# Weighting the input of the third dense layer, multiplying by the adjacency first, and storing a token's two rows side by side

### What is the reference?

```python
def _L0_ffn_ref(features, ...):                      # layer 3 of the kernel: dense over 6 experts
    rh = relu(features @ router_w1 + router_b1)
    top_w, top_i = top_k(softmax(rh @ router_w2 + router_b2), 2)
    routing_weights = softmax(top_w)
    h1 = relu(einsum('bsd,edh->bseh', features, expert_w1) + expert_b1)
    h2 = relu(einsum('bseh,ehf->bsef', h1, expert_w2) + expert_b2)
    expert_out = einsum('bsef,efo->bseo', h2, expert_w3) + expert_b3
    return sum(take_along(expert_out, top_i) * routing_weights)

def _L1_gnn_ref(x, adj, ...):
    h = relu(einsum('ts,bsh->bth', adj, x @ Wg0 + bg0))
    h = relu(einsum('ts,bsh->bth', adj, h @ Wg1 + bg1))
    ...                                              # four LSTMs over windows of 1 to 4 steps

def _L1_ffn_ref(x, ...):
    shared = gelu(x @ W1s + b1s) @ W2s + b2s
    topw, topi = top_k(softmax(x @ Wr), 2)           # 2 of 8 experts, 128 -> 512 -> 128 each
    return shared + sum over the two of weight * (gelu(x @ W1p[e] + b1p[e]) @ W2p[e] + b2p[e])

x = x + _L0_gnn_ref(layernorm(x), ...)
x = x + _L0_ffn_ref(layernorm(x), ...)
x = x + _L1_gnn_ref(layernorm(x), adj, ...)
x = x + _L1_ffn_ref(layernorm(x), ...)
```

### What was edited?

Dense FFN: the routing weights are turned with TensorE and kept in a DRAM scratch; for each group and expert a DMA reads a row of 512 weights and spreads it over the 128 partitions. The second layer's result plus its bias is multiplied by that row, then split by a ReLU on ScalarE and a subtraction on VectorE; layer 3 is then a `product` that accumulates over the six experts in one PSUM bank, with one more matmul for the biases. ScalarE copies the sum out, TensorE turns it back, and VectorE adds it to X once for each group. The subtractions that split layer 1's input and output go to GpSimd. Filling `rows_scratch` moves from this stage to the graph network's. Graph network: the adjacency is applied to the untransposed group, Wg0 then by a `product`, with a new copy and subtraction to split its input; the bias row is adj times bg0, made once; every PSUM tile has two banks, and the pipeline is 7 groups deep in place of 5. Rows of `outs_scratch`: a token's two rows are neighbours, and the tokens of one partition follow each other. The last stage reads both rows with one DMA, and ScalarE weights the second.

```diff
...
+        mask_dram = nc.dram_tensor("mask_scratch", (G, E0, NB, P), F32, kind="Internal").ap()
...
-        ffn0_sb = take(FFN0_COLS)
...
+        RELU, MIXED, MASKS = 2, 2, 3
+        work = take(RELU + MIXED + MASKS, W)
+        raw0 = work.rearrange("p a b -> p (a b)")[:, 0:3 * E0 * D]
...
+            mask_turned, mask_kept = sem("d_mask_turned"), sem("d_mask_kept")
+
+            @block.tensor
+            def _(pe):
+                for e in range(E0):
+                    last = nc.tensor.transpose(banks[e // 4][:, (e % 4) * P:(e % 4 + 1) * P], mask0[:, :, e], ident)
+                last.then_inc(mask_turned, 1)
+
+            @block.scalar
+            def _(act):
+                act.wait_ge(mask_turned, 1)
+                nc.scalar.copy(maskT[:, 0:4, :], banks[0][:, :].rearrange("p (a b) -> p a b", b=P))\
+                    .then_inc(mask_kept, 1)
+
...
+            @block.sync
+            def _(sp):
+                sp.wait_ge(mask_kept, 2)
+                for b in range(NB):
+                    sp.dma_start(mask_dram[:, :, b, :], maskT[b:B:NB, :, :]).then_inc(s_mask, 16)
+                sp.wait_ge(s_mask, 16 * NB)
...
+        h1 = work[:, 0:RELU, :]
+        mixed = work[:, RELU:RELU + MIXED, :]
+        masks = work[:, RELU + MIXED:RELU + MIXED + MASKS, :]
...
             def _(sp):
-
-                with sp.Fori(0, BLOCKS) as j:
-                    sp.dma_start(rows_dram.rearrange("(n q p) c -> p n q c", p=P, q=NQ)[:, bass.ds(j, 1)],
-                                 fill[:, :, :]).then_inc(s_fill, 16)
+                sp.wait_ge(w_low, 1)
+                with sp.Fori(0, G // 2) as it:
+                    for u in range(2):
+                        g = it * 2 + u
+                        sp.wait_ge(ys_low.sem, ys_low.done(g))
+                        sp.dma_start(Y[0:E0, cols(g)].rearrange("e (o c) -> e o c", o=1),
+                                     mask_dram.rearrange("g e q p -> e g (q p)")[:, bass.ds(g, 1), :])\
+                            .then_inc(rows_loaded[u], 16)
+                        for e in range(E0):
+                            i = (u * E0 + e) % MASKS
+                            sp.wait_ge(mixed_ready.sem, mixed_ready.done(g * E0 + (e - MASKS)))
+                            sp.dma_start(masks[:, i:i + 1, :],
+                                         mask_dram.rearrange("g e q p -> g (e q p)")
+                                         [bass.ds(g, 1), e * W:(e + 1) * W]
+                                         .unsqueeze(0).broadcast_to([P, 1, W]))\
+                                .then_inc(mask_loaded[i], 16)
 
...
                 def layer2(g, v, e):
                     n = g * E0 + e
                     pe.wait_ge(h1_low.sem, h1_low.done(n))
-                    pe.wait_ge(h2_ready.sem, h2_ready.done(n - 2))
-                    w = slice((E0 + e) * D, (E0 + e + 1) * D)
-                    product(psH2[e % 2][:, :], w12[:, 0, w], w12[:, 1, w], h1s[e % 3][0], h1s[e % 3][1], True, True)\
+                    pe.wait_ge(mixed_ready.sem, mixed_ready.done(n - 2))
+                    w = layer(1, e)
+                    product(psH2[e % 2][:, :], w123[:, 0, w], w123[:, 1, w], h1s[e % 3][0], h1s[e % 3][1], True, True)\
                         .then_inc(h2_done.sem, 1)
 
                 def layer3(g, v, e):
                     n = g * E0 + e
-                    pe.wait_ge(h2_ready.sem, h2_ready.done(n))
-                    pe.wait_ge(o_used.sem, o_used.done(n - 2))
+                    if e == 0:
+                        pe.wait_ge(o_kept.sem, o_kept.done(g - 2))
+                    pe.wait_ge(h2_low.sem, h2_low.done(n))
+                    w = layer(2, e)
+                    product(psO[v][:, :], w123[:, 0, w], w123[:, 1, w], h2s[e % 2][0], h2s[e % 2][1], e == 0, False)\
+                        .then_inc(l3_done.sem, 1)
+
+                def biases3(t, g, v):
+
+                    pe.wait_ge(rows_loaded[v], t.it * 16 + 16 if t.u else t.it * 16)
+                    nc.tensor.matmul(psO[v][:, :], b3rows[0:E0, :], Y[0:E0, cols(g)], start=False, stop=True)\
+                        .then_inc(o_done.sem, 1)
+
+                def turn_back(g, v):
+                    pe.wait_ge(o_kept.sem, o_kept.done(g))
+                    pe.wait_ge(y_added.sem, y_added.done(g - 1))
                     for b in range(NB):
-                        last = nc.tensor.matmul(psO[e % 2][:, b * D:(b + 1) * D], h2[:, e % 2, b * P:(b + 1) * P],
-                                                w3of[2][e], start=True, stop=True)
-                    last.then_inc(o_done.sem, 1)
-
-                def turn_weights(g, v):
-
-                    pe.wait_ge(mk_ready.sem, mk_ready.done(g))
-                    pe.wait_ge(bias_used.sem, bias_used.done(g - 1))
-                    for b in range(NB):
-                        last = nc.tensor.transpose(psM[0:E0, b * P:(b + 1) * P], mk[:, v, b * E0:(b + 1) * E0], ident)
-                    last.then_inc(mt_done.sem, 1)
-
-                def biases3(g, v):
-
-                    pe.wait_ge(mkT_ready.sem, mkT_ready.done(g))
-                    for b in range(NB):
-                        last = nc.tensor.matmul(psM[:, b * D:(b + 1) * D], mkT[0:E0, v, b * P:(b + 1) * P],
-                                                b3rows[0:E0, :], start=True, stop=True)
-                    last.then_inc(bias_done.sem, 1)
+                        last = nc.tensor.transpose(psY[:, b * D:(b + 1) * D], oT[:, b * P:(b + 1) * P], ident)
+                    last.then_inc(y_done.sem, 1)
...
                             layer1(*t.group(d), ee)
-                        d, ee = ahead(e, -1)
+                        d, ee = ahead(e, -2)
                         if t.has(d):
                             layer3(*t.group(d), ee)
-                        if e == 1 and t.has(1):
-                            turn_weights(*t.group(1))
-                        if e == 3 and t.has(1):
-                            biases3(*t.group(1))
+                        if e == 1 and t.has(-1):
+                            biases3(t, *t.group(-1))
+                        if e == 3 and t.has(-1):
+                            turn_back(*t.group(-1))
 
...
+                def high2(g, v, e):
                     n = g * E0 + e
-                    act.wait_ge(h2_done.sem, h2_done.done(n))
-                    act.wait_ge(o_done.sem, o_done.done(n - 2))
-                    nc.scalar.activation(h2[:, e % 2, :], psH2[e % 2][:, :], ACT.Relu, bias=b12[1][e])\
-                        .then_inc(h2_ready.sem, 1)
+                    act.wait_ge(mixed_ready.sem, mixed_ready.done(n))
+                    act.wait_ge(l3_done.sem, l3_done.done(n - 2))
+                    nc.scalar.activation(h2s[e % 2][0], mixed[:, e % 2, :], ACT.Relu).then_inc(h2_high.sem, 1)
 
...
+                def keep_out(g, v):
+                    act.wait_ge(o_done.sem, o_done.done(g))
+                    act.wait_ge(y_done.sem, y_done.done(g - 1))
+                    nc.scalar.copy(oT, psO[v][:, :]).then_inc(o_kept.sem, 1)
+
                 def body(t):
                     for e in range(E0):
-                        if t.has(0):
-                            relu2(*t.group(0), e)
+                        d, ee = ahead(e, -1)
+                        if t.has(d):
+                            high2(*t.group(d), ee)
                         if e == 0 and t.has(1):
                             high_y(*t.group(1))
                         d, ee = ahead(e, 3)
                         if t.has(d):
                             relu1(*t.group(d), ee)
                             high1(*t.group(d), ee)
-                        if e == 2 and t.has(1):
-                            g, v = t.group(1)
-                            act.wait_ge(mt_done.sem, mt_done.done(g))
-                            act.wait_ge(bias_done.sem, bias_done.done(g - 2))
-                            nc.scalar.copy(mkT[0:E0, v, :], psM[0:E0, :]).then_inc(mkT_ready.sem, 1)
+                        if e == 2 and t.has(-1):
+                            keep_out(*t.group(-1))
...
-                                        ALU.subtract).then_inc(w_low, 1)
+            @block.gpsimd
+            def _(pool):
+                ys_low.open(pool)
+                h1_low.open(pool)
+
+                def low_y(g, v):
+                    pool.wait_ge(ys_high.sem, ys_high.done(g))
+                    nc.gpsimd.tensor_tensor(ys[v][1], Y[:, cols(g)], ys[v][0].bitcast(F32), ALU.subtract)\
+                        .then_inc(ys_low.sem, 1)
 
                 def low1(g, v, e):
                     n = g * E0 + e
-                    dve.wait_ge(h1_high.sem, h1_high.done(n))
-                    nc.vector.tensor_tensor(h1s[e % 3][1], h1[:, e % 2, :], h1s[e % 3][0].bitcast(F32), ALU.subtract)\
+                    pool.wait_ge(h1_high.sem, h1_high.done(n))
+                    nc.gpsimd.tensor_tensor(h1s[e % 3][1], h1[:, e % 2, :], h1s[e % 3][0].bitcast(F32), ALU.subtract)\
```

(290 more changed lines are left out.)

89 lines of the change are left out of this document (34 added, 55 removed).

### What does the profiler show before the change?

The page is one execution under the profiler, slowest core; times in us unless marked ns, Lnnn a source line. Parts: engine busy times, 40 slices in busy tenths (PEclk is TensorE's granted clock), DMA queues, the critical chain, the costliest instruction groups (busy, mean ns, idle before and its releaser), DMA issues. The chain is left out here.

```text
span 2847.5 us, 52537 instructions
## 1 busy us (share of the span) xinstructions
PE 2368.5 (83%) x13188; PEld 1954.8 (69%) x13188; DVE 2164.7 (76%) x5293; ACT 1700.3 (60%) x2826; POOL 612.7 (22%) x600
## 2 busy tenths in 40 slices
PE   3997986999999999789898996827777799999950
PEld 3995953888888889567797773315565577777740
DVE  7666965778788865777787889776665699999969
ACT  1551333888888734778787873403333488888840
POOL 0000000000000000000000002217777456666640
PEclk7997997999999999999999995858888899999975
DMA  3000000910000000000000001001111122222239
GB/s 138 0 0 0 0 18 21 226 28 0 0 0 0 0 30 0 0 0 0 1 0 1 0 1 38 29 13 52 50 49 50 45 79 80 78 81 81 77 89 313
DMA packets 135205, 118.83 MB, mean 42 GB/s; under 512 B 13040, under 2 KB 119664, under 8 KB 133872
## 3 DMA queue, kind: packets, MB, share of 16 engines
q1 hardware_dynamic: 113136, 73.60, 10.1%
q0 software_dynamic: 17408, 36.21, 3.8%
q10 hardware_dynamic: 4608, 8.39, 0.8%
HBM read 54.12 MB, written 64.03 MB: 41 GB/s over the span
## 5 line engine op out<-in xcount | busy, mean ns | idle before, releaser
L251 PE MATMUL bank<-t 128*128 128x512 f32 (+1 forms) x2008 | 833.3, 415 | 82.4 <-DVE t L1410 70.7
L252 PE MATMUL bank<-t 128*128 128x512 f32 (+1 forms) x2008 | 784.0, 390 | 0.0
L253 PE MATMUL bank<-t 128*128 128x512 f32 (+1 forms) x2008 | 783.1, 390 | 0.0
L251 PEld LDWEIGHTS bank<-t 128*128 128x128 f32 x2008 | 391.9, 195 | 191.8 <-issue 67.8
L253 PEld LDWEIGHTS bank<-t 128*128 128x128 f32 x2008 | 390.2, 194 | 77.2
L252 PEld LDWEIGHTS bank<-t 128*128 128x128 f32 x2008 | 392.3, 195 | 54.5
L1377 ACT ACTIVATE t<-bank,t 128x512 f32<-128x512 f32 (+1 forms) x504 | 295.3, 640 | 89.2 <-PE bank L253 66.0
L1979 POOL DMA_INDIRECT outs_scratch<-t x288 | 297.1, 1031 | 212.2 <-DMA outs_scratch<-t 103.2
L1744 POOL DMA_INDIRECT rows_scratch<-t x256 | 263.9, 1031 | 188.0 <-DVE t L1781 107.2
L2099 ACT ACTIVATE t<-bank,t 128x512 f32<-128x512 f32 x288 | 197.7, 686 | 45.0 <-PE bank L253 44.6
L1134 POOL COPY t<-t 128x24 f32 x32 | 20.4, 639 | 912.8 <-PEq L77 488.9
(11 more groups left out here) (240 smaller groups left out, 4120.9 us busy)
## 6 DMA issues: line engine op xcount, KB each, us to landing
rows_scratch<-fill SPq DMA_DIRECT2D x72, 264.0 KB, 6.1
t<-rows_scratch SPq DMA_DIRECT2D x72, 264.0 KB, 2.9
t<-outs_scratch SPq DMA_DIRECT2D x64, 256.0 KB, 4.2
X<-xT_dram SPq DMA_DIRECT2D x8, 1024.0 KB, 14.0
out_dram<-X ACTq DMA_DIRECT2D x32, 256.0 KB, 3.9
t<-ffn_dram SPq DMA_DIRECT2D x9, 512.0 KB, 3.5
outs_scratch<-t POOLq DMA_INDIRECT x288, 2.3
rows_scratch<-t POOLq DMA_INDIRECT x256, 2.3
```

The source lines that it names most:

```text
L251: nc.tensor.matmul(dst, w_low, x_high, start=start, stop=False)
L252: nc.tensor.matmul(dst, w_high, x_low, start=False, stop=False)
L253: return nc.tensor.matmul(dst, w_high, x_high, start=False, stop=stop)
```

### How long did it take before?

| | us |
|---|---|
| time, median of 3 runs (lowest to highest) | 2838.9 (2832.38 to 2839.69) |
| time of the profiled execution: its span | 2847.5 |
| PE busy | 2368.5 |
| DVE busy | 2164.7 |
| ACT busy | 1700.3 |
| POOL busy | 612.7 |

### What was expected?

The prediction took TensorE to bound the dense FFN and graph network, and VectorE the last stage: 2838.9 - 22 - 11 - 11 = 2795 us, range 2772 to 2825 us.

### Did it help?

Faster: a run takes 2.3% less time than it did.

The changed kernel takes 2773.1 us (median of 4 runs, 2772.8 to 2774.1), the kernel before 2839.3 us beside it: a ratio of 0.9766, with a 95% interval of 0.9748 to 0.9783. That is 66 us off, where 44 us were forecast. It lies in the forecast range of 2772 to 2825 us, but only 1 us above its lower end.

A forecast was written before the change was run, and what follows sets the result against it.

The forecast's parts named there:

- the forecast's 0.23 us each: Dense FFN, the follow-up run's forecast: each added layer-3 matmul costs TensorE 0.23 us, six a group.
- all three savings: Net gains forecast: dense FFN 22 us, graph network 11 us, last stage 11 us.
- allowance of 0.3 us for ScalarE: Dense FFN: period taken as 14.2 us a group, above TensorE's 13.9, with ScalarE close behind.
- the forecast's 12.8 us: Dense FFN: ScalarE's activation, cast, new ReLU and two copies sum to 12.8 us a group before waits.
- 10 us for turning and storing the weights: Dense FFN: turning weights, storing them in DRAM, waiting, and splitting more weights gives back about 10 us.
- half of 2.35 us: Dense FFN: one GpSimd subtraction takes half of 2.35 us; seven take 8.2 us, which fits.
- the dangers: Ways to a slower kernel, among them GpSimd's subtraction slowed by VectorE's traffic to 15.8 us a dense group; slower 0.06.
- the bound named beside TensorE: Graph network: VectorE's work rises from 2.4 to about 3.3 us, so 3.6 us a group, against TensorE's 3.4.
- The deeper pipeline: Graph network: its deeper pipeline costs 2 us of the 13 us saved.
- the moved fill would not touch the bound: Graph network: filling the rows' scratch moves into this stage without touching its bound, TensorE; no cost counted.
- The condition on the transfers: Last stage: 11 us saved, at 2.0 to 2.1 us a group, if the DMAs with larger pieces keep pace.
- The other side: GpSimd or ScalarE sets 15.8 us a dense group, scattering slows expert blocks by 15 us: about 2860 us; slower 0.06.

The follow-up runs named there:

- the kernel with the fourth matmul: Changed kernel plus a remainder-times-remainder matmul in each layer-3 product of the dense FFN, six more a group: 2815.4 us, 0.9911 of the kernel before.

### Why was the prediction right on the direction and 22 us short?

**The main cause.** The kernel is 66 us faster because TensorE, which has no gap in the dense FFN and the graph network, got less work there, and because a last stage that was close to two limits was relieved of both. Alone, the dense FFN's part took the kernel from 2842.9 to 2806.0 us, 36.9 us off, the graph network's part took 21.4 us off and the scratch rows with the last stage 17.2 us. The three add up to 75.5 us, not 66, but all three are taken against the same median of before; the product of their ratios is 0.974, within the uncertainty of the 0.977 of all together, and the stages' own times in the traces give 33, 20 and 17 us. With six more matmuls a group put into the new dense stage the kernel took 2815.4 us, 42 us more; at the forecast's 0.23 us each they make 44 us.

The direction was not luck: each part gave time where the forecast put it. That the time still lies in the range, 1 us from its end, is in part luck, since all three savings came out larger than forecast.

**Dense FFN: mechanism right, one allowance too large.** The forecast said that TensorE's work falls to 13.9 us a group, and then took 14.2 because ScalarE comes close behind. It measured 13.89 us. The allowance of 0.3 us for ScalarE, 10 us over 32 groups, is the mis-sized term; per group 1.41 us came off instead of 1.0. TensorE had no gap there. ScalarE was less busy than the forecast's 12.8 us, which adds up durations of records that overlap in time: a cast starts at 699.44 us and lasts 0.62, and the next ReLU starts at 699.96. Busy was 235.3 us of the 280 us from 580 to 860 us, so 11.7 us a group. The 10 us for turning and storing the weights were about right, at 12: on one chip the kernel with the new dense stage starts its first ReLU at 504.4 us and those with the old one at 495.8 to 496.0 us, and from the last ReLU to the graph network's first matmul it needs 3.6 us more. In sum this part gave 36.9 us, where 22 were forecast; the trace's pieces, 45 - 12, give 33 of them.

**GpSimd keeps up.** Its subtraction was estimated at half of 2.35 us. It takes 1.37 us on average, and 1.8 us for the input of layer 1: seven a group are 10.0 us instead of 8.2, still below 13.9. The sum left out what the forecast named only among the dangers, that GpSimd and VectorE slow each other. GpSimd's first subtraction of the input ran while VectorE was idle and took 1.25 us; the median of that line is 1.79. VectorE's subtraction with both inputs in SBUF took 869 ns beside GpSimd and 685 ns with GpSimd idle, while its instruction that reads one input from PSUM took 745 and 749 ns. The Trainium skill ("SBUF — State Buffer", "SBUF: two separate sides") says that a VectorE instruction with two SBUF inputs and a GpSimd instruction that reads SBUF exclude each other for the whole instruction; the two durations here agree with it in direction. None of it reached the end, since neither engine was the bound. With these subtractions on VectorE instead, in a fixed order among its other work, the kernel took 2890.2 us and a group 17.65 us, with waits handed around between VectorE, ScalarE and TensorE.

**Graph network: the bound named beside TensorE did not bind.** The forecast gave TensorE 3.4 us a group and took 3.6, as VectorE rises to 3.3. It measured 3.35 us, with VectorE busy 34.6 of 40 us and waiting for TensorE. That is 2.9 us of VectorE a group, not 3.3, a sum of durations that overlap like ScalarE's. So the 0.2 us for VectorE is the term that was off. The deeper pipeline was given 2 us and cost none that shows: this part alone took 20 us off the stage, from 130.8 to 110.8 us, and 21.4 us off the kernel, where 11 were forecast. That the moved fill would not touch the bound was right: with it the old graph network still made 362 records in 40 us, and was 1.3 us longer at most.

**Last stage: the bound right, its work over-counted.** The forecast counted VectorE's work, 2.4 us a group down to 2.0 or 2.1, and asked the transfers only to keep pace. VectorE was indeed the bound, before and after: apart from its first read it waited for a transfer once before, 1 us, and never after, while the queue of the reads waited for it 27 and 24 times. But it measured 1.85 us a group, again because durations were added: four additions of 0.346 us each are over in 1.13 us. The condition on the transfers mattered more than it seemed. In the steady part of the old stage they ran close behind VectorE, with a DMA share of 1.07 at 329 GB/s beside 55 of 60 us of VectorE. With ScalarE weighting the second row and the rows left as they were, VectorE waited for them 25 times, they made 339 GB/s, and the stage from the last scatter to the end took 86.3 us instead of 90.8. With the pieces of 4 KB as well it took 74.0 us, at 398 GB/s, and the kernel was 17.2 us faster, where 11 were forecast. So the new layout is what turns the lighter engines into time. The Trainium skill ("DMA: Bandwidth & Descriptors", "Where 436 GB/s comes from") puts the ceiling of the fabric at 435 GB/s and that of HBM for one core at about 358. The 398 GB/s of reads and writes together, with VectorE and not the transfers setting the pace, lie between the two figures. So the second one was not the limit of this mix on one core, and the measurement decides.

**The other side.** The way to a slower kernel was GpSimd or ScalarE at 15.8 us a group and slower scatters. Neither came: GpSimd is busy 197.8 of 280 us in the dense stage, TensorE keeps 13.89 us, and the expert blocks take 474 to 475 us with either layout of the rows.

### What carries over to other kernels?

Where one engine has no gap in a stage, count its own work for the new version and take that as the period; a second engine busy for about 85% of it added nothing in two stages here, where each handoff is used one to three steps later. Don't get that second engine's work by adding up the durations of its records: they overlap here, and the sums were 9% above the busy time in the first two stages and 18% in the last. Slack is needed, though: moving two subtractions into the fixed order of a busy engine cost 117 us with no engine full. Where an engine at 90% bounds a stage, read the DMA share, the GB/s and the waits in the steady part of that stage, and after the change again: here the transfers bound it as soon as VectorE alone was relieved, so two limits that lie close together must both be moved.

### What was not expected of the hardware?

- The DMA queues moved 398 GB/s in reads and writes together with reads in pieces of 4 KB, while VectorE set the pace. With reads in pieces of 512 bytes, and the transfers setting the pace, they moved 339 GB/s at a higher busy share (1.14 against 1.01).
- VectorE's subtraction with two SBUF inputs took 685 ns with GpSimd idle, 869 ns beside GpSimd's subtractions and 959 ns in the kernel with the fourth matmul. GpSimd's subtraction of layer 1's output took 1277 ns at least and 1732 ns at most, that of its input 1255 ns with VectorE idle and 1792 ns in the median.
- ScalarE's and VectorE's records overlap by about 0.1 us where one follows the other at once: four additions of 346 ns take 1.13 us.
- Scattering 512-byte rows with those of neighbouring positions 128 KB apart took as long as with them side by side: 2.2 us from issue to landing in both, and 474.3 us for the expert blocks against 474.9 us, with the new and the old rows on the same chip.
- 200 to 240 GB/s of transfers beside the graph network left TensorE's rate at 362 records in 40 us.
